# Entering the seventh stage by batch, with its weights split earlier

### What does this kernel compute?

```python
x = x + _L3_xattn_ref(_layernorm(x), ctx, mask, ln_g, ln_b, cln_g, cln_b, Wq, Wkv, Wout, W1, W2)

xn = layer_norm(x, ln_g, ln_b)            # a second norm of the normalised rows
cn = layer_norm(context, cln_g, cln_b)
q = (xn @ Wq).reshape(b, n, 16, 64).transpose(0, 2, 1, 3) * scale
k, v = jnp.split(cn @ Wkv, 2, axis=-1)
attn = jax.nn.softmax(jnp.einsum('bhid,bjd->bhij', q, k) + mask[:, None], axis=-1)
out = jnp.einsum('bhij,bjd->bhid', attn, v)
out = out.transpose(0, 2, 1, 3).reshape(b, n, 1024) @ Wout
val, gate = jnp.split(xn @ W1, 2, axis=-1)
out = out + jax.nn.silu(gate) * val @ W2
```

### What does the change do?

Ten chunks of 1024 columns of the four large matrices (Wq, W1, Wout, W2) are loaded in the third stage, split there by GpSimd into fp16 halves and stored to device memory. The sixth stage loads the halves of Wq, the small weights and the context of the first batch, and normalises that context in its router. It adds the returned rows of the first batch only; the seventh stage adds those of the others during the attention of the batch before. The seventh stage loads the halves of the other three matrices, merges the two norms of a batch into one (the variance is scaled and shifted instead), and does the context and the keys of the first batch before its rows. The reciprocals are lifted by 4096, split by VectorE into two fp16 parts and spread by fp16 matmuls, two for each float32 one, that add up in the bank; ScalarE's copy scales them back. In the first stage the junk tile is cut to free memory.

```diff
+        if self.twice:
+            link(nc.vector.tensor_scalar(self.var[:], self.mv[:, :, 1], 1.0 + self.eps, self.eps ** 2, ALU.mult, ALU.add))
+        else:
+            link(nc.vector.tensor_scalar(self.var[:], self.mv[:, :, 1], self.eps, None, ALU.add))
...
+class ProjectionSplit:
+    RING, M = 3, 1024
+    PARTS = (("wq", 2048), ("w1", 4096), ("wout", 2048), ("w2", 2048))
+    def __init__(self, st):
+        self.nc, dram = st.nc, st.core.dram
+        self.raw, self.parts = st.sb("raw_ring", [P, self.RING, self.M]), st.sb("parts_ring", [P, self.RING, 2, self.M], F16)
+        self.raw_in = [st.sem(f"raw_in{i}") for i in range(self.RING)]
+        self.parts_out = [st.sem(f"parts_out{i}") for i in range(self.RING)]
+        self.hi_made, self.lo_made = st.sem("split_hi_made"), st.sem("split_lo_made")
+        def cuts(total, size):
+            return [slice(at, at + size) for at in range(0, total, size)]
+        self.chunks = [(self.M, dram["l3x_weights"][:, at], dram["l3x_parts"][:, :, at])
+                       for at in cuts(sum(cols for _, cols in self.PARTS), self.M)]
+        self.all = len(self.chunks)
+    def load(self, sp, c):
+        cols, source, _ = self.chunks[c]
+        if c >= self.RING:
+            sp.wait_ge(self.lo_made, c - self.RING + 1)
+        sp.dma_start(self.raw[:, c % self.RING, 0:cols], source).then_inc(self.raw_in[c % self.RING], 16)
+    def store(self, sp, c):
+        cols, _, target = self.chunks[c]
+        sp.wait_ge(self.lo_made, c + 1)
+        sp.dma_start(target, self.parts[:, c % self.RING, :, 0:cols]).then_inc(self.parts_out[c % self.RING], 16)
+    def sync(self, sp):
+        for c in range(self.RING):
+            self.load(sp, c)
+        for c in range(self.all):
+            self.store(sp, c)
+            if c + self.RING < self.all:
+                self.load(sp, c + self.RING)
+        for i in range(self.RING):
+            sp.wait_ge(self.parts_out[i], 16 * len(range(i, self.all, self.RING)))
+    def pool_chunks(self, pool, first, last):
+        G = self.nc.gpsimd
+        for c in range(first, last):
+            i, turn = c % self.RING, c // self.RING
+            cols = self.chunks[c][0]
+            raw, hi, lo = self.raw[:, i, 0:cols], self.parts[:, i, 0, 0:cols], self.parts[:, i, 1, 0:cols]
+            pool.wait_ge(self.raw_in[i], turn * 16 + 16)
+            if turn:
+                pool.wait_ge(self.parts_out[i], turn * 16)
+            pool.nop(nofuse=True)
+            G.tensor_copy(hi, raw).then_inc(self.hi_made, 1)
+            pool.wait_ge(self.hi_made, c + 1)
+            G.tensor_tensor(lo, raw, hi, ALU.subtract).then_inc(self.lo_made, 1)
...
+            split.sync(sp)
...
-            for b in range(B):
-                norm.pool(pool, b)
+            norm.pool(pool, 0)
+            norm.pool(pool, 1)
+            split.pool_chunks(pool, 0, 2)
+            norm.pool(pool, 2)
+            split.pool_chunks(pool, 2, 4)
+            norm.pool(pool, 3)
+            split.pool_chunks(pool, 4, split.all)
...
+def load_returned(sp, dram, y_in, b, c, landed):
+
+    at = (c * B + b) * S
+    sp.dma_start(y_in, dram["y_rows"][at:at + S, :].rearrange("(j p) d -> p j d", p=P)).then_inc(landed, 16)
+
+
+def add_returned(core, y_in, b):
+
+    rows = core.x[:, b * TT:(b + 1) * TT, :]
+    return core.nc.vector.tensor_tensor(rows, rows, y_in, ALU.add)
...
-        for b in range(B):
-            for c in range(2):
-                at = (c * B + b) * S
-                sp.dma_start(self.y_in[:, c, b * TT:(b + 1) * TT, :],
-                             self.dram["y_rows"][at:at + S, :].rearrange("(j p) d -> p j d", p=P)).then_inc(self.y_back[b], 16)
+        for c in range(2):
+            load_returned(sp, self.dram, self.y_in[:, c], 0, c, self.y_back)
...
-        for b in range(B):
-            dve.wait_ge(self.y_back[b], 32)
-            for c in range(2):
-                rows = self.core.x[:, b * TT:(b + 1) * TT, :]
-                self.nc.vector.tensor_tensor(rows, rows, self.y_in[:, c, b * TT:(b + 1) * TT, :], ALU.add
-                                             ).then_inc(self.added, 1)
-                dve.wait_ge(self.added, 2 * b + c + 1)
-
-
-def relu_experts_stage(core):
+        dve.wait_ge(self.y_back, 32)
+        for c in range(2):
+            add_returned(self.core, self.y_in[:, c], 0).then_inc(self.added, 1)
+            dve.wait_ge(self.added, c + 1)
...
+            entry.sync(sp, ctx_in, entry_in)
...
+            def context():
+                dve.wait_ge(ctx_in, 16)
+                norm_ctx.vector(dve, 0, lambda j: entry.ctx[:, j, :], lambda j: entry.ctx[:, j, :], ctx_ready)
+
+            link = router.vector(dve, context)
...
+class Entry:
+    WQ = ProjectionSplit.PARTS[0][1]
+    def __init__(self, core, ctx):
+        self.core, nc = core, core.nc
+        def sb(name, shape, dt=F32):
+            return ctx.enter_context(nc.sbuf_tensor(f"l3x_{name}", shape, dt))
+        self.wq = sb("wq", [P, 2, self.WQ], F16)
+        self.wk, self.wv, self.gains = sb("wk", [P, DC, P]), sb("wv", [P, DC, 64]), sb("gains", [P, 4, DC])
+        self.ctx = sb("ctx", [P, TT, D])
+    def sync(self, sp, ctx_in, rest_in):
+        dram = self.core.dram
+        sp.dma_start(self.ctx[:], dram["ctx"][0].rearrange("(j p) d -> p j d", p=P)).then_inc(ctx_in, 16)
+        sp.dma_start(self.gains[:], dram["l3x_gains"]).then_inc(rest_in, 16)
+        for dst, name in ((self.wk, "l3x_wk"), (self.wv, "l3x_wv")):
+            sp.dma_start(dst[:], dram[name].rearrange("(c p) n -> p c n", p=P)).then_inc(rest_in, 16)
+        sp.dma_start(self.wq[:], dram["l3x_parts"][:, :, 0:self.WQ]).then_inc(rest_in, 16)
...
-            for n, (_, raw) in raws.items():
-                source = dram[f"l3x_{n}"].rearrange("(c p) n -> p c n", p=P)
-                sp.dma_start(raw.rearrange("p (c n) -> p c n", c=source.shape[1]), source).then_inc(raw_in[n], 16)
+            at = entry.WQ
+            for dst, (n, cols) in zip((w1, wout, w2), ProjectionSplit.PARTS[1:]):
+                sp.dma_start(dst[:], dram["l3x_parts"][:, :, at:at + cols]).then_inc(w_in[n], 16)
+                at += cols
...
+                for c in range(2):
+                    if b > 1 or c:
+                        sp.wait_ge(collected, 2 * (b - 1) + c)
+                    load_returned(sp, dram, y_in[:], b, c, y_back)
...
-            for n, name in enumerate(("w1", "wout", "w2")):
-                w, raw = raws[name]
-                pool.wait_ge(raw_hi, n + 2)
-                G.tensor_tensor(w[:, 1, :], raw, w[:, 0, :], ALU.subtract).then_inc(others_split, 1)
+            G.tensor_copy(ident_half[:], core.ident[:]).then_inc(ident_ready, 1)
...
                 pe.wait_ge(inv_ready, group + 1)
+                if group == 0:
+                    pe.wait_ge(ident_ready, 1)
                 for j in range(2):
                     at = HALF + j * P
-                    for i in range(2):
-                        rows = slice(i * HD, (i + 1) * HD)
-                        unit = 2 * j + i
-                        last = nc.tensor.matmul(ps[rows, av_bank(group), at:at + P],
-                                                inv[:, group % GROUPS, unit:unit + 1].to_broadcast([P, HD]), core.ident[:],
-                                                start=True, stop=True, tile_position=(0, i * HD))
+                    for part in range(2):
+                        for i in range(2):
+                            rows = slice(i * HD, (i + 1) * HD)
+                            unit = 2 * j + i
+                            last = nc.tensor.matmul(ps[rows, av_bank(group), at:at + P],
+                                                    inv_parts[:, part, group % GROUPS, unit:unit + 1].to_broadcast([P, HD]),
+                                                    ident_half[:], start=(part == 0), stop=(part == 1),
+                                                    tile_position=(0, i * HD))
                 last.then_inc(inv_spread, 1)
 
             def head(b):
-                return [lambda: (turn(b, xn, 0), turn(b, xn, 1)), lambda: (turn(b, ctx, 0), turn(b, ctx, 1)),
-                        lambda: keys(b), lambda: values(b)]
+                rows, context = ((lambda src=src: (turn(b, src, 0), turn(b, src, 1))) for src in (xn, ctx))
+                if b == 0:
+                    return [context, lambda: keys(b), rows, lambda: values(b)]
+                return [rows, context, lambda: keys(b), lambda: values(b)]
...
-            for n, (w, raw) in raws.items():
-                act.wait_ge(raw_in[n], 16)
-                nc.scalar.activation(w[:, 0, :], raw, ACT.Copy).then_inc(raw_hi, 1)
...
+            def returned(b, c):
+                dve.wait_ge(y_back, 32 * (b - 1) + 16 * (c + 1))
+                add_returned(core, y_in[:], b).then_inc(collected, 1)
+                dve.wait_ge(collected, 2 * (b - 1) + c + 1)
+
             def norms(b):
 
```

(126 more changed lines are left out.)

40 lines of the change are left out of this document (20 added, 20 removed).

### Where does the old version spend its time?

How to read it: one execution, slowest core, us unless ns; L and a number is a source line. 1 busy time by engine, 2 the same in 40 slices (tenths; PEclk the granted TensorE clock), 3 DMA queues, 4 the chain that set the end, 5 groups by cost and what they waited for, 6 DMA issues and landing times. The chain is left out here.

```text
span 1863.1 us, 30267 instructions
## 1 busy us (share of the span) xinstructions
PE 1561.5 (84%) x10502; PEld 1036.1 (56%) x10502; DVE 1029.6 (55%) x2714; ACT 846.8 (45%) x1757; POOL 531.8 (29%) x573
## 2 busy tenths in 40 slices
PE   5999887783568588957999999999999945999994
PEld 2232476561256356744557466656746724888883
DVE  6444555557782652356773685486366365444443
ACT  2767423133510112315773676377377412555551
POOL 3100110001240073424182065028205415333321
PEclk8999896895899899987999999999999977999997
DMA  3000200201061036853032023003202114777775
GB/s 127 1 1 1 92 12 1 91 1 47 1 224 40 25 106 195 249 190 137 6 140 83 1 94 125 11 25 133 84 1 97 61 54 153 235 237 236 235 227 170
DMA packets 90015, 183.79 MB, mean 99 GB/s; under 512 B 10624, under 2 KB 56576, under 8 KB 89544
## 3 DMA queue, kind: packets, MB, share of 16 engines
q1 hardware_dynamic: 72360, 123.76, 20.5%
q0 software_dynamic: 17536, 58.51, 9.1%
HBM read 143.91 MB, written 44.40 MB: 101 GB/s over the span
## 5 line engine op out<-in xcount | busy, mean ns | idle before, releaser
L3470 ACT ACTIVATE l3x_prob<-l3x_biased,l3x_neg_max 128x512 f32<-128x512 f32 x256 | 183.9, 721 | 38.6 <-DVE l3x_neg_max L3566 35.3
L3566 DVE CUSTOM_DVE_ANT_0 l3x_biased<-ps,l3x_mask 128x512 f32<-128x512 f32 x256 | 173.5, 681 | 14.9 <-PE ps L3344 8.6
L2925 PE MATMUL ps<-l3f_x_hi,l3f_w 128*128 128x256 f16 x1012 | 171.3, 274 | 3.8 <-DVE l3f_x_lo L3052 2.4
L410 ACT ACTIVATE l0x_prob<-ps 128x1024 f32<-128x1024 f32 x128 | 122.4, 1028 | 70.3 <-PE ps L361 70.3
L3354 PE MATMUL ps<-ident,l3x_prob 128*128 128x128 f32 x1024 | 143.3, 284 | 1.4 <-ACT l3x_prob L3470 1.4
L2925 PE MATMUL ps<-l3f_x_lo,l3f_w 128*128 128x256 f16 x506 | 138.7, 274 | 0.0
L3479 ACT ACTIVATE l3x_probT<-ps 128x512 f32<-128x512 f32 x192 | 112.3, 587 | 44.5 <-PE ps L3354 44.2
L3370 PE MATMUL ps<-l3x_probT,l3x_v 128*64 128x256 f32 x1024 | 124.6, 385 | 5.0 <-ACT l3x_probT L3479 5.0
L3354 PEld LDWEIGHTS ps<-ident,l3x_prob 128*128 128x128 f32 x1024 | 112.5, 143 | 28.2 <-issue 22.2
L3041 DVE TENSOR_TENSOR l3f_h<-l3f_silu,ps 128x256 f32<-128x256 f32 x115 | 48.3, 421 | 140.6 <-ACT l3f_silu L2990 140.6
L2925 PEld LDWEIGHTS ps<-l3f_x_hi,l3f_w 128*128 128x128 f16 x1012 | 99.5, 98 | 18.5 <-issue 4.3
(11 more groups left out here) (629 smaller groups left out, 3545.5 us busy)
## 6 DMA issues: line engine op xcount, KB each, us to landing
l3f_w<-l3f_parts SPq DMA_DIRECT2D x23, 1408.0 KB
l3f_w<-l3f_parts SPq DMA_DIRECT2D x23, 768.0 KB, 6.4
l3x_raw<-in_l3f_weights POOLq DMA_DIRECT2D x32, 544.0 KB, 3.9
l3f_parts<-l3x_raw_parts POOLq DMA_DIRECT2D x32, 544.0 KB, 3.2
l2f_w<-in_l2f_w SPq DMA_DIRECT2D x46, 256.0 KB, 3.1
xs_rows<-in_blank_rows SPq DMA_DIRECT2D x1, 5934.0 KB, 28.0
l2f_xs<-xs_rows SPq DMA_DIRECT2D x23, 258.0 KB, 3.2
l2f_y_in<-y_rows SPq DMA_DIRECT2D x8, 512.0 KB, 6.9
```

The costliest lines, as they stand in the source:

```text
L410: nc.scalar.activation(prob[:, n % KEPT, 2 * h:2 * h + 2, :], ps[:, bank:bank + 2, :], ACT.Sigmoid, scale=0.25).then_inc(prob_ready, 1)
L2925: last = nc.tensor.matmul(ps[:, f % RING, g * N:(g + 1) * N], w13[:, i, part, c * 2 * F + at:c * 2 * F + at + P], x[:, i, c, :], start=(n ...
L3470: nc.scalar.activation(prob[:, unit % 4, :], biased[:, unit % 4, :], ACT.Exp, scale=-1.0, bias=neg_max[:, u // 4, u % 4:u % 4 + 1], accum_ ...
L3566: V.tensor_tensor_reduce(out=biased[:, unit % 4, :], in0=ps[:, u % 3, :], in1=mask[:, u % 8 // 2, :], scale=-1.0, scalar=3.0e38, op0=ALU.a ...
```

### How long did it take before?

| what | us |
|---|---|
| median time of the kernel before | 1869.55 |
| the profiled execution, its own time | 1864.95 |
| its span in the profile | 1863.1 |
| third stage, from its first to the next stage's first instruction on GpSimd | 352.80 to 418.41 |
| TensorE busy over the span | 1561.5 (84%) |
| TensorE busy from 915 to 1190 (275 us of the seventh stage) | 267.20 |
| TensorE busy from 830 to 850 (20 us at its entry) | 3.91, granted clock 0.50 |
| GpSimd busy over the span | 531.8 (29%) |

### Did it help?

Faster: a run takes 1.3% less time than it did.

The changed kernel takes 1844.55 us (median of four runs, 1842.71 to 1852.34) against 1869.73 us before. The ratio is 0.9873, with a 95% interval of 0.9854 to 0.9891: 1869.73 times 0.0127 is 23.7 us won. The profiled execution took 1845.5 us, its span is 1843.7 us; that of before was with 1864.95 us some 5 us under its own median, so the two traces differ by 19.4 us only.

What follows compares the result with a forecast made beforehand. TensorE was taken to bound the attention, and a chain through VectorE the seventh stage's entry. Gains of 23 (entry) and 12 (spread) less 2 (third stage) make 33 us, so 1836 us, range 1823 to 1851.

Steps and rivals of the forecast that it cites:

- 23 us won by an earlier entry of the seventh stage: Entry of the seventh stage: projections start 22 to 23 us earlier than 858.8, near 836; counted as 23 us.
- 12 us by the cheaper spread of the reciprocals: Attention, seventh stage: fp16 matmuls spread the reciprocals in 0.35 us instead of 0.54; 64 groups at 0.19 give 12 us.
- about 2 us lost: Third stage: GpSimd's chunks, 34 us in all, make the third norm's root late; about 2 us lost beyond VectorE's slack.
- the late root of a norm: Third stage: the third norm gets its root some 9 us late, most of it covered by VectorE's slack.
- the strongest way to the other side: GpSimd's splits outlast the third stage by 15 us, reciprocals stall TensorE 0.5 us per group: about 1880 us; slower 0.05.
- if the two added steps of VectorE stay hidden, which its idle time suggests: Attention: condition for the 12 us, that VectorE's two extra steps per group fit its idle time.
- VectorE's wait in the router: Sixth stage: the context's norm fits into VectorE's wait of 7.5 us in the router.
- The halves of W1 were there in time: Entry of the seventh stage: W1 should arrive by the time the values hold TensorE, to about 836.

### Why was the prediction right about the gain and wrong in two of its terms?

The forecast was 1836 us (1823 to 1851); measured are 1844.55. The range holds it, and it is faster, as said. The sum had three terms: 23 us won by an earlier entry of the seventh stage, 12 us by the cheaper spread of the reciprocals, 2 us lost in the third stage to the splitting of the weights. The first was right, the second was not kept in full, and the third was too small by a factor of four.

**The main cause of the gain is the shorter entry of the seventh stage, 22.4 us.** From the first add of returned rows, at the end of the sixth stage, to the first projection it took 39.7 us before and 17.2 us after; 7.9 us of that lie ahead of the seventh stage's first instruction and 14.5 us behind it. With the adds of all four batches put back, the sixth stage took 8.2 us more and the kernel 1850.8 us instead of 1844.6, so deferring six adds is worth some 6 us; in the attention, where TensorE sets the pace, the batches with the adds and without them agree within 0.25 us. With the four matrices split at the entry again, as before, the first projection came 13.6 us later in the stage: ScalarE's casts of the weights, one of which waited 3.5 us for its transfer, stood ahead of the high part of the keys, which waited from about 834.6 to 844.5, and GpSimd's subtractions held VectorE's low part of the rows (5.04 us instead of 1.22). With one norm less and the keys ahead of the rows, but the split at its old place, the first projection starts 27.1 us after the stage does, where before it was 28.0: without the early split the other reorderings bring hardly anything. What the early split would bring without them was not run. The forecast of 22 to 23 us for the entry was right to a microsecond, the first projection included (13 us after the start of the stage, measured 13.4), with the keys' four matmuls as slow as before (3.78 us, at a granted clock of 0.50).

**The step "about 2 us lost" in the third stage was wrong: it lost 7.9 us (65.6 to 73.5).** The argument counted GpSimd's time and the late root of a norm (the small step that GpSimd does for it), and took VectorE's steps at their old length. That GpSimd's splits slow VectorE there was named, as the strongest way to the other side, but had no place in the sum. In the trace VectorE's tensor-by-scalar steps of 0.40 us took up to 2.29 us beside GpSimd's splitting; the four of the last norm took 5.79 us instead of 1.38. That the overlap is the cause is shown: with two waits that let GpSimd split only after these steps, the stage took 65.7 us again and the kernel 1837.0 us, with the same chunks and the same transfers. The third norm's root did come late, 23.5 us after the start of the stage instead of 17.6, but it was as late (23.7) in that kernel, whose stage is as short as before. The trace of before had a hint: the low part of the rows took 3.85 us at the entry, beside GpSimd's subtractions, and 1.2 us in the other three batches.

The Trainium skill, page "SBUF — State Buffer", section "Who interferes with whom", says that a VectorE instruction in a two-port mode (copies, casts and tensor-by-scalar steps between tiles in SBUF, the on-chip memory, can enter one) and GpSimd exclude each other for a whole instruction, and that a VectorE instruction with two inputs in SBUF contends with a GpSimd instruction that reads there. The traces agree: in the changed kernel's third stage a tensor-by-scalar step of 0.17 us on 128x2 elements took 1.80 us and ended where GpSimd's subtraction did (381.3), and with the split back at the entry the low part that took 5.04 us started at 849.10, beside a subtraction that ended at 853.05, and was done 1.09 us later.

**The step "if the two added steps of VectorE stay hidden, which its idle time suggests" held in most groups, not in those with norms.** For the fp16 spread VectorE makes two parts of each reciprocal, in two more steps for every group of four attention units. The spread itself saved more than forecast, 0.22 us a group instead of 0.19, 14 us in 64 groups. But from its first projection to its end the stage won only 8.9 us. With this spread alone, the kernel before took 1860.6 us instead of 1868.6 in the same comparison, 8 us less, and the same stretch was 6.6 us shorter. The three batches in which the next one is normalised lost 4.0, 4.0 and 4.6 us instead of about 1.7 each. A share of idle time over a stage did not show this: before the change VectorE was busy for 168 of 275 us in the attention, but for 18.5 of the 20 us from 1080 to 1100, where a batch is normalised.

With the two steps replaced by reciprocals, which GpSimd's work does not hold up (177 to 180 ns for each of 128), the first such batch lost 3.2 us, and with one reciprocal and no further step 2.35 us. So 0.8 us go with the kind of the two steps and 0.85 us with their number. The other 0.65 us above the old 1.7 are not settled: in both kernels GpSimd held the norms' own steps longer instead (24 of them took 16.9 and 19.3 us, 13.1 in the changed kernel). That a held step need not cost anything shows in the last batch, which normalises nothing: seven of the added steps took 0.78 to 1.86 us for 0.17 there, and the batch took 84.85 us, with reciprocals 84.86.

Put together: 22.4 from the entry, 8.9 from the rest of the stage, less 7.9 in the third stage make 23.4 us, and the ratio of the times gives 23.7. That the two agree is in part luck: the two traces differ by 19.4 us only, since the five other stages took 4.2 us more in this one, and they differ by up to 2.8 us each even in a kernel that leaves them as they were.

The context's norm did fit into VectorE's wait in the router: the sixth stage got 8.0 us shorter, about what the six adds take that left it, and with the adds back it took 217.1 us, 0.3 more than before. The halves of W1 were there in time, as TensorE went from Wq to the first use of W1 without a gap (849.33, 849.76).

### What carries over to other kernels?

Before work is given to an idle GpSimd, see which steps VectorE does meanwhile: a step that takes 0.4 us alone took up to 2.3 us, until GpSimd's instruction was done. A wait that lets GpSimd start only behind such steps can be free: two of them took 7.6 us off here. Small steps added to an engine with idle time are to be counted in the groups where that engine already has extra work, not over the stage.

### What did the runs show of the hardware that was not expected?

A VectorE step on four columns was held by GpSimd as long as one on 256 (2292 ns at most, for some 0.4 us): in the changed kernel tensor-by-scalar on 128x4 took 169 ns at best and 2260 ns at most, and a subtraction of two 128x4 tiles 161 to 2241 ns. Reciprocals of the same four columns never were: the 128 that stood in place of these steps took 177 to 180 ns, and 59 of them began and ended inside a GpSimd instruction. And GpSimd's cast, with one input, holds as well: in the third stage of the changed kernel the third norm's variance step ended at 371.74, after 0.75 us instead of 0.17, when the cast that began at 370.68 and took 1.04 us was done.
